# Moving a kernel's scratch writes to another engine's DMA queue and re-placing its weight loads and top layers

## The diff under test

- The entries are written by ACT's queue, in one DMA with both whole copies (`twice`), at a place in ACT's program; the steps 0 and 1 ahead of the loop, step s+2 in iteration s. SyncE's queue keeps the reads.
- The extra fields of the next group are gathered and written two steps ahead of the group.
- Three of the four loads of `w1` go out ahead of the first read; the other weights go out at steps 1, 4, 6 and 8.
- The top layers use a free half of layer 2's bank in place of `x1_ps`, are spread over other steps (`TOPS`), and the last three blocks of pair 2 stand behind the last step's layer 1.
- TensorE runs 5 small matmuls at each filling place in steps 0 to 7 where there is no layer 2.
- VectorE spreads step s-1's turned fields between chunks 1 and 2 of step s, not at the end of step s-1; the turn itself stands one chunk earlier.

```diff
-AGAIN_P = 96
-ROWS = NM + AGAIN_P * SLOTS // STEP
+ROWS = NM + MAIN
...
+TOPS = [((0, 1), {12: 4, 16: 3}), ((2, 3), {20: 4, 24: 3}), ((4, 5), {28: 4}), ((6,), {}), ((7,), {})]
...
         def top_bank(u, i):
-            return products[i % 2][:, 0:GB] if TOPS[u][1] is None else x1_ps[:, 0:2 * GB]
+            n = len(TOPS[u][0]) * GB
+            return products[i % 2][:, 0:n] if i >= sum(TOPS[u][1].values()) else l2_ps[:, 2 * GB:2 * GB + n]
...
         def _(sp):
-            def write(s):
-                at = s % SCRATCH
-                main = emb[:, s % EMBS, :, :].rearrange("p j d -> p (j d)")
-                sp.wait_ge(gathered[s % EMBS], 16 * SLOTS * (s // EMBS + 1))
...
             def load(s):
-                sp.wait_ge(written, 16 * WRITES * (s + 1))
+                sp.wait_ge(written, 16 * (s + 1))
                 sp.wait_ge(extra_written, 16 * GROUP * (s // GROUP + 1))
...
+            for i in range(W1_EARLY):
+                load_w1(i)
+            write_extra(0)
             for s in range(STEPS):
-                if s % GROUP == 0:
...
-                    write_extra(s // GROUP)
-                write(s)
                 load(s)
+                if s % GROUP == 2 and s + 2 < STEPS:
+                    write_extra(s // GROUP + 1)
...
         def _(pool):
+            for s in range(STEPS):
...
+                if s % GROUP == 2 and s + 2 < STEPS:
+                    gather_extra(s // GROUP + 1)
+                gather(s)
...
         def _(pe):
...
                     layer2(layer2_in(s), at, at + L2_FIELDS[i])
+                elif s < 2 * GROUP:
+                    keep_busy(5)
...
+            def keep_busy(n):
+                for i in range(n):
+                    nc.tensor.matmul(l2_ps[:, 0:P], eye[:, :], eye[:, :], start=True, stop=True)
...
-            top_layers(3, 0)
+            top_layers(2, 4)
             multiply_layers(end, 0)
-            top_layers(3, 1)
+            top_layers(2, 5)
+            top_layers(2, 6)
             multiply_layers(end, 1)
...
         def _(act):
+            def write(s):
+                entries = emb[:, s % EMBS, :, :].rearrange("p j d -> p (j d)")
+                base = x_d[s % SCRATCH, 0:1, :]
+                twice = bass.AP(base.tensor, base.offset, [[SLOTS * D, P], [NM * COLS, 2], [1, SLOTS * D]])
+                act.wait_ge(gathered[s % EMBS], 16 * SLOTS * (s // EMBS + 1))
+                nc.scalar.dma_start(twice, entries.unsqueeze(1).broadcast_to([P, 2, SLOTS * D])).then_inc(written, 16)
...
-            for c in range(SPLIT):
+            write(0)
+            for c in range(CHUNKS):
+                if c == 3:
+                    write(1)
                 prepare(0, c)
             for s in range(STEPS):
+                end_fill_top(s, 0)
+                end_fill_top(s, 1)
                 prepare(s + 1, 0)
                 copy_x1(s)
                 prepare(s + 1, 1)
...
                 copy_x1t(s)
                 prepare(s + 1, 3)
-                end_fill_top(s, 0)
+                end_fill_top(s, 2)
                 if s:
                     copy_prod(s - 1, 1)
+                if s + 2 < STEPS:
+                    write(s + 2)
                 prepare(s + 1, 4)
...
         def _(dve):
             for s in range(STEPS):
-                for c in range(MULTS):
+                for c in range(CHUNKS):
                     multiply_fields(s, c)
+                    if c == 1 and s:
+                        spread_x(s - 1)
                     if c >= 2:
                         take_low(s, c - 2)
...
-                spread_x(s)
+            spread_x(STEPS - 1)
```

More of the change, by code:

```diff
@@ L53 @@
 LOADS = ((0,), (1, 2), (3, 4), (5, 6))
-SPLIT = 7
-MULTS = SPLIT + (SPLIT < CHUNKS)
 RING = 3
@@ L67, with layer2_in, top_blocks, top_blocks_to @@
 L2_STEP = sum(L2_FIELDS)
-TOPS = [((0, 1), 12), ((2, 3), 20), ((4, 5), 28), ((6,), None), ((7,), None)]
-TOP_BLOCKS = (2, 2, 2, 1)
+TOPS = [((0, 1), {12: 4, 16: 3}), ((2, 3), {20: 4, 24: 3}), ((4, 5), {28: 4}), ((6,), {}), ((7,), {})]
+TOP_STEPS = [(s, u, i) for u, (_, steps) in enumerate(TOPS) for k, s in enumerate(steps)
+             for i in range(sum(list(steps.values())[:k]), sum(list(steps.values())[:k + 1]))]
+def layer2_in(s):
+    return s // GROUP - 1 if s % GROUP and s > GROUP else None
+def top_blocks(s):
+    return [(u, i) for at, u, i in TOP_STEPS if at == s]
+def top_blocks_to(s):
+    return sum(at < s for at, u, i in TOP_STEPS)
 def constants():
@@ L109, in build @@
         z = sb("z", [P, ZS, CHUNKS, COLS])
-        high = sb("high", [P, SPLIT, COLS], F32R)
-        low = sb("low", [P, SPLIT, COLS], F32R)
+        high = sb("high", [P, CHUNKS, COLS], F32R)
+        low = sb("low", [P, CHUNKS, COLS], F32R)
         xb = sb("xb", [P, 2, BLOCKS, OWNERS, NM])
@@ L127, in product @@
         def product(s, c):
-            return products[((SPLIT + 1) * s + c) % RING]
+            return products[((CHUNKS + 1) * s + c) % RING]
         def top_bank(u, i):
-            return products[i % 2][:, 0:GB] if TOPS[u][1] is None else x1_ps[:, 0:2 * GB]
+            n = len(TOPS[u][0]) * GB
+            return products[i % 2][:, 0:n] if i >= sum(TOPS[u][1].values()) else l2_ps[:, 2 * GB:2 * GB + n]
         def top_columns(u):
@@ L174, in build @@
         CONSTS = 2
-        WRITES = 2
+        W1_EARLY = 3
         W1_LOADS, W1_FIELDS = 4, 10
         WEIGHT_LOADS = 7
-        def top_blocks_to(s):
-            return max([MLP * u + sum(TOP_BLOCKS[:s - at]) for u, (_, at) in enumerate(TOPS)
-                        if at is not None and at < s], default=0)
         def load_of(c):
             return next(i for i, chunks in enumerate(LOADS) if c in chunks)
[L188 to L198, removed]
         block = ctx.enter_context(nc.Block())
@@ L229, in load @@
                 if s >= ZS:
-                    sp.wait_ge(made, MULTS * (s - ZS + 1))
+                    sp.wait_ge(made, CHUNKS * (s - ZS + 1))
                     sp.wait_ge(x_turned, s - ZS + 1)
-                    if SPLIT < CHUNKS:
-                        sp.wait_ge(used, MULTS * (s - ZS + 1))
                 sp.dma_start(first[0:K, s % ZS, :], rows_of(s, 0, 0, 1)).then_inc(first_loaded[s % ZS], 16)
@@ L237, in load, with load_w1 @@
                                  rows_of(s, CHUNKS, chunks[0], len(chunks))).then_inc(loaded[s % ZS][i], 16)
+            def load_w1(i):
+                m = slice(i * W1_FIELDS, min((i + 1) * W1_FIELDS, NF))
+                sp.dma_start(w1_sb[:, m, :], w1.rearrange("(m n) o -> n m o", n=NO)[:, m, :]).then_inc(w1_loaded, 16)
             sp.dma_start(idx[:, 0:2, :], ids[:, 0:2, :]).then_inc(ids_loaded[0], 16)
@@ L247, in _ @@
                 sp.dma_start(x_d[i, NF, :].rearrange("(b e) -> b e", e=D), zero[:, :]).then_inc(zeros_written, 16)
+            for i in range(W1_EARLY):
+                load_w1(i)
+            write_extra(0)
             for s in range(STEPS):
-                if s % GROUP == 0:
[L251 to L255, removed]
-                    write_extra(s // GROUP)
-                write(s)
-                load(s)
[L259 to L263, removed]
+                load(s)
+                if s % GROUP == 2 and s + 2 < STEPS:
+                    write_extra(s // GROUP + 1)
+                if s == 1:
+                    for i in range(W1_EARLY, W1_LOADS):
+                        load_w1(i)
+                if s == 4:
                     sp.dma_start(weights[:, WT1_AT:WT2_AT].rearrange("p (c h) -> p c h", h=H1),
@@ L267, in _ @@
                     sp.dma_start(b2_sb[:, :], b2).then_inc(weights_loaded, 16)
-                if s == W1_LOADS + 1:
+                if s == 6:
                     sp.dma_start(weights[:, WT2_AT:WTD_AT].rearrange("p (c h) -> p c h", h=H2),
@@ L271, in _ @@
                     sp.dma_start(wt3_sb[:, :], wt3).then_inc(weights_loaded, 16)
-                if s == W1_LOADS + 2:
+                if s == 8:
                     sp.dma_start(weights[0:ND, WTD_AT:WEIGHTS], wt1d).then_inc(weights_loaded, 16)
@@ L283, in _, with gather_extra @@
         def _(pool):
-            for g in range(GROUPS):
-                pool.wait_ge(ids_ready, min(g + 1, 2))
+            def gather_extra(g):
                 if g >= 2:
@@ L292, in _, with gather @@
                     ).then_inc(extra_gathered[g % 2], 16)
[L293 to L301, removed]
+            def gather(s):
+                if s >= EMBS:
+                    pool.wait_ge(written, 16 * (s - EMBS + 1))
+                for j in range(SLOTS):
+                    at = EXTRA + s % GROUP * SLOTS + j
+                    pool.indirect_dma_start(
+                        emb[:, s % EMBS, j, :], None, tables,
+                        bass.IndirectOffsetOnAxis(ap=rows_at[:, s // GROUP, at:at + 1].bitcast(U32), axis=0),
+                    ).then_inc(gathered[s % EMBS], 16)
+            pool.wait_ge(ids_ready, 1)
+            gather_extra(0)
+            for s in range(STEPS):
```

(129 more changed lines are left out.)

## The program it belongs to

```python
e = jnp.stack([tbl_0[ids[:, 0]], ..., tbl_38[ids[:, 38]]], axis=1)   # (1024, 39, 16)
Xi, res = e, []
for W in (W0, W1):                    # W0 (39*39, 128), W1 (39*128, 128)
    z = jnp.einsum('bmd,bnd->bdmn', e, Xi)
    z = z.reshape(B, D, M0 * Xi.shape[1])
    Xi = jnp.einsum('bdp,po->bod', z, W)
    res.append(Xi)
z = jnp.sum(jnp.concatenate(res, axis=1), axis=-1)                   # (1024, 256)
h = jnp.concatenate([z, dense_ctx], axis=1)                          # (1024, 272)
h = jnp.maximum(h @ W_top1 + b_top1, 0.0)
h = jnp.maximum(h @ W_top2 + b_top2, 0.0)
y = h @ W_top3
```

## The kernel as it stood

| what | value |
|---|---|
| median of 3 runs | 501.05 us (500.89 to 505.14) |
| profiled execution: its time, its span | 498.61 us, 496.8 us |
| PE / PEld busy | 426.2 us (86%) / 328.9 us (66%) |
| DVE / ACT / POOL busy | 312.8 us (63%) / 230.2 us (46%) / 296.0 us (60%) |
| chain that ended last, by engine | DMA 33%, PE 32%, SyncE's queue 21%, POOL 6% |
| chain, largest line | DMA rows<-emb 28% |
| TensorE's mean granted clock | 0.918 of full speed |

### Profiler output for the unedited kernel

The page is one execution under the profiler, slowest core; times in us unless marked ns, Lnnn a source line. Parts: engine busy times, 40 slices in busy tenths (PEclk is TensorE's granted clock), DMA queues, the critical chain, the costliest instruction groups (busy, mean ns, idle before and its releaser), DMA issues.

```text
span 496.8 us, 7541 instructions
## 1 busy us (share of the span) xinstructions
PE 426.2 (86%) x2476; PEld 328.9 (66%) x2476; DVE 312.8 (63%) x487; ACT 230.2 (46%) x437; POOL 296.0 (60%) x316
## 2 busy tenths in 40 slices
PE   7954885578887898869999998799998998999997
PEld 7932554357665676547886776467875885678795
DVE  2054666476677777767668986746689988377000
ACT  1033344344455554545456554534556664255322
POOL 6777777777777777777777777777777500000000
PEclk9977677878999799989999999869999998599999
DMA  3187677867667666666667767676666655550000
GB/s 101 29 215 194 180 171 179 222 187 194 179 161 180 191 168 170 173 182 181 156 169 185 199 164 191 178 191 172 185 185 184 185 179 177 178 167 0 2 1 1
DMA packets 51810, 78.36 MB, mean 158 GB/s; under 512 B 13141, under 2 KB 31066, under 8 KB 51770
## 3 DMA queue, kind: packets, MB, share of 16 engines
q1 hardware_dynamic: 41786, 75.29, 52.0%
q0 software_dynamic: 9984, 2.58, 6.2%
HBM read 73.49 MB, written 4.35 MB: 157 GB/s over the span
## 4 chain that ended last, share of the span: by engine, by line
DMA 33%; PE 32%; SPq 21%; POOL 6%; issue 5%; DVE 2%; ACT 1%; DVEq 0%; ACTq 0%
DMA rows<-emb 28%; SPq L236 10%; PE l_ps L364 8%; POOL emb L298 5%; PE x_ps L313 4%; PE prod_ps L350 4%; PE x_ps L315 3%; PE x_ps L314 3%; DMA z<-rows 3%; SPq L234 3%; SPq L214 3%; SPq L207 3%; PE x_ps L387 2%; PE x_ps L392 2%; DMA emb<-in_tables,rows_at 1%
## 5 line engine op out<-in xcount | busy, mean ns | idle before, releaser
L298 POOL DMA_INDIRECT emb<-in_tables,rows_at x288 | 273.0, 948 | 87.8 <-issue 85.6
L463 ACT CAST high<-products 126x512 fp32r<-126x512 f32 x224 | 132.6, 598 | 161.1 <-DVE products L572 159.9
L572 DVE TENSOR_TENSOR products<-z,first_ps 126x512 f32<-126x512 f32 x224 | 151.2, 694 | 88.3 <-DMA z<-rows 75.6
L585 DVE TENSOR_TENSOR low<-products,high 126x512 fp32r<-126x512 f32 x224 | 148.5, 683 | 14.3 <-ACT high L463 14.3
L313 PE MATMUL x_ps<-high,ws_h 126*128 126x512 f32 x224 | 106.8, 477 | 22.6 <-DVE low L585 18.2
L314 PE MATMUL x_ps<-high,ws_l 126*128 126x512 f32 x224 | 95.3, 426 | 0.0
L315 PE MATMUL x_ps<-low,ws_h 126*128 126x512 f32 x224 | 95.2, 425 | 0.0
L364 PE MATMUL l_ps<-prod,w_sb 128*128 128x128 f32 x624 | 84.3, 281 | 0.0
L313 PEld LDWEIGHTS x_ps<-high,ws_h 126*128 126x128 f32 x224 | 46.5, 207 | 52.7 <-DVE low L585 31.8
L364 PEld LDWEIGHTS l_ps<-prod,w_sb 128*128 128x128 f32 x624 | 75.3, 191 | 6.5 <-issue 6.2
L350 PE MATMUL prod_ps<-xb,x1t 64*128 64x160 f32 x512 | 56.6, 343 | 14.3 <-ACT prod L484 14.3
(11 more groups left out here) (39 smaller groups left out, 191.3 us busy)
## 6 DMA issues: line engine op xcount, KB each, us to landing
z<-rows SPq DMA_DIRECT2D x96, 504.0 KB
first<-rows SPq DMA_DIRECT2D x32, 252.0 KB
z<-rows SPq DMA_DIRECT2D x32, 252.0 KB
emb<-in_tables,rows_at POOLq DMA_INDIRECT x288
rows<-emb SPq DMA_DIRECT2D x32, 72.0 KB
w_sb<-in_w SPq DMA_DIRECT2D x3, 640.0 KB
rows<-emb SPq DMA_DIRECT2D x32, 54.0 KB
weights<-in_wt SPq DMA_DIRECT2D x2, 512.0 KB, 7.8
```

Source lines behind the costliest of these rows:

```text
L298: pool.indirect_dma_start(emb[:, s % EMBS, j, :], None, tables, bass.IndirectOffsetOnAxis(ap=rows_at[:, g, at:at + 1].bitcast(U32), axis=0 ...
L463: nc.scalar.copy(high[0:K, c, :], product(s, c)[0:K, :]).then_inc(split_high, 1)
L572: nc.vector.tensor_tensor(product(s, c)[0:K, :], z[0:K, s % ZS, c, :], first_ps[0:K, :], ALU.mult).then_inc(made, 1)
L585: nc.vector.tensor_tensor(low[0:K, c, :], product(s, c)[0:K, :], high[0:K, c, :], ALU.subtract).then_inc(split_low, 1)
```

## On the chip

The kernel now needs 2.4% more time.

| what | before | after |
|---|---|---|
| median | 500.97 us (498.81 to 505.14) | 512.96 us (511.75 to 516.3) |
| ratio after / before | | 1.024, 95% interval 1.0155 to 1.0325 |
| profiled span | 496.8 us | 509.7 us |
| first read of step 0, of step 6, of step 31 goes out at | 22.48, 114.75, 434.06 us | 22.75, 110.07, 454.90 us |
| a round from step 6 to step 31 | 319.31 / 25 = 12.77 us | 344.83 / 25 = 13.79 us |

The kernel is slower by 12 us; the interval lies above 1, though it leaves open whether the loss is over 2%. The two profiled spans differ by 12.9 us. A round is the time from the first read of one step to that of the next. Three parts make the difference up: the read of step 6 goes out 4.7 us earlier (114.75 - 110.07), the 25 rounds behind it cost 25 x 1.02 = 25.5 us, and the end gives back 7.9 us.

A forecast was written before the change was run, and what follows sets the result against it. Bound by a device-memory round trip of 13.28 us a step; the change closes a new round of 14.4 us, 1.1 us more, 31 times: +35 us, and -4 us at the end, giving 532 us, between 513 and 552.

The forecast's parts named there:

- a new round of reads, products and write: ACT's write for step s+2 waits for step s+1's reads and products, and step s+2's read for that write; +35 us.
- the sum of that round, 14.4 us: Reads 8.0, VectorE 3.4, ACT 1.3 and write 1.7 us together; 1.1 us more than before, 31 times.
- ACT's 1.3 us: In ACT's program ahead of the write: rounding chunk 3, 0.60 us, and copying a product half, 0.71 us.
- from the first read until VectorE starts product 1: Chunks 1 and 2 land 8.0 us after a step's first read goes out.
- VectorE up to the end of product 3: VectorE does products 1, 2 and 3, one difference and the spreading put between them: 3.4 us.
- write until the next read: A write with no reads in front takes 1.7 us until the read behind it goes out.
- The 13.28 us of before: Round of the kernel before, from first reads of steps 0 and 31: 13.28 us, the base for the 1.1 us loss.
- TensorE's clock might fall: TensorE's granted clock may fall with longer waits, widening the range upwards; no size given.
- The end: Behind the last read VectorE is no longer a step behind, but three top-layer blocks move there: -4 us.
- The strongest way to a faster kernel: Reads land much sooner, leaving only the gathers' 12.2 us a step: about 464 us; faster by over 1% 0.09.

## Afterwards

### Why the prediction had the direction and the mechanism, and missed the size

**Main cause, shown.** The new place of the write in ACT's program costs the time. With the write alone put back on SyncE's queue and all else of the change kept, the kernel took 480.2 us; with it on ACT's queue as changed, 513.0 us; on ACT's queue but at the front of the iteration, 470.8 us; one chunk later than changed, 542.3 us in a single run. So it is the place and not the queue. As changed, the write of step s+2 stands behind the rounding of chunk 3 of step s+1, which needs the reads of step s+1, and the reads of step s+2 need the write.

**The forecast.** 532 us, between 513 and 552, slower. The kernel is slower at 512.96 us, by 12 us and not by 31. That a new round of reads, products and write binds from step to step was right. The step that failed is the sum of that round, 14.4 us, which measured (454.90 - 22.75) / 31 = 13.94: over 31 rounds that is 14 of the 18 us by which the forecast was too high. The other 4 are the end. Among the terms it is the one for ACT that was furthest off.

**The term that was mis-sized: ACT's 1.3 us.** The forecast let the write wait until ACT had rounded chunk 3 (0.6 us) and copied a product half (0.7 us), since it stands behind both in the program. The trace shows next to nothing, 0.03 us in the round looked at closely: product 3 ends at 194.13, and the write is issued at 194.16 us, when the rounding starts, 0.48 us before the copy starts. It was so in nearly all steps, with 0.15 us in the mean, and with the write one chunk later it went out with the start of chunk 4's rounding in the same way. The write waited for what the rounding waited for, VectorE's product, and not for the work ahead of it to be done. The Trainium skill, "Perfetto Trace Analysis", sections "DVE / Act Engine Instruction (TENSOR_ADD, Activation, etc)" and "DMA Instruction — HWDGE (DVE, Sync)", describes that order: a compute instruction is pushed to a queue, where it waits, and the sequencer, which fetches the engine's instructions, goes on; a DMA is carried out by the sequencer itself. The trace agrees as to the work ahead, with the 0.48 us above; that the sequencer goes on past a wait it does not show, since the write never left before that rounding had started.

**The other terms of the round.** By the queues' and VectorE's timelines, in the mean of the steps 1 to 30: from the first read until VectorE starts product 1 8.0 us forecast, 7.7 measured; VectorE up to the end of product 3 3.4 and 3.8; write until the next read 1.7 and 2.3. With 1.3 and 0.15 for ACT that is 14.4 and 13.9. The two terms that were too small hid most of ACT's 1.3 us; that the sum is off by only 0.5 is luck in part.

**What it was compared with.** The 13.28 us of before were a mean that held six early rounds of 15.4 us, (114.75 - 22.48) / 6, and 25 rounds of 12.77. As a total it was right, and so it is not why the forecast missed; but the loss does not lie evenly, 1.1 us in each of 31 rounds. In the six early rounds the change gains: they take 14.6 us, near the forecast's 14.4, and the read of step 6 goes out at 110.07 and not at 114.75 us. The 25 rounds behind take 13.79 us and lose 1.02 each. That TensorE's clock might fall did not come: it rose from 0.918 to 0.977.

**The end.** Forecast -4 us, measured -7.9. Before, VectorE began step 31's products 14.4 us after its first read went out (448.46 - 434.06), because it was still at the spreading of the step before, which waited for TensorE; after, 4.65 us. That is 9.75 us back; from there to the end it takes 1.8 us more (50.15 for 48.34), with three blocks of the top layers moved there. VectorE's timeline at the first products of step 31, before (two lines) and after:

```profile
447.74 0.81 DVE L592 TENSOR_TENSOR xb<-products,own 128x624 f32<-128x624 f32 x1 [2.56 <-PE products L334]
448.46 1.88 DVE L572 TENSOR_TENSOR products<-z,first_ps 126x512 f32<-126x512 f32 x3
...
459.55 0.70 DVE L585 TENSOR_TENSOR products<-z,first_ps 126x512 f32<-126x512 f32 x1 [0.68 <-DMA z<-rows]
```

**The rival.** The strongest way to a faster kernel, reads so much sooner that only the gathers' 12.2 us are left, did not come about with this placement, since the next read still waited for the 7.7 us of the reads before it. With the write at the front of ACT's iteration the time came near, 470.8 us, where that way had been priced at 464, but by another way: the gathers had landed 0.95 to 6.6 us before the write from step 7 on, and what was left is a round over two steps of 24.5 us, from the reads of one step through VectorE's last product to the write, and then the reads, of the step after next.

**What stays open.** The terms do not simply add. The spreading between products 1 and 2 lies in the round with 0.8 us, but with it taken out the kernel gained 5 us in all and not 25: the wait for chunk 3 took some 10 of them, and the writes, issued earlier, took longer to land. Which of the other parts makes the 4.5% that the change without the write's move gains was not separated, and neither was what binds in the round over two steps.

### What to carry to other kernels

When a DMA moves into a compute engine's program, write down what the instructions ahead of it wait for, and follow that until it either ends or comes back to the same DMA one iteration later. A transfer that is meant to run ahead must stand ahead of everything that depends on the transfer before it: here the kernel took 471 us with the write at the front of the iteration, 513 with the same write, in the same queue, in its middle, and 542 one chunk on. At the front the way back to the same DMA takes two steps and not one, so that one step's reads overlap the other's products. A sum of changes hides this: the rest gained 4.5%, and only a run with the one part undone showed both.

### What the runs showed of the hardware that was not expected

A DMA issue in ACT's program overtook compute instructions that stand ahead of it: in the kernel after, the write was issued 0.08 to 0.84 us ahead of the start of the copy before it in all 29 steps that have one. It did not overtake without limit: in 27 of the 30 writes of the loop it went out within 0.04 us behind the start of the rounding before that copy, in the other three 0.7 to 1.9 us behind it, never ahead.

How long a write took to land went with how long after the reads it was issued, and not with its queue. In the kernel after, 144 KB written from ACT's queue let the waiting read go out 1.9 to 2.4 us after the write was issued in most steps, but 2.6 to 5 us in a few. With the write at the front of ACT's iteration the same 144 KB took 2.3 and 2.4 us where the write was issued 12.5 and 13.8 us after a first read, and 4.3 to 10.4 us where it was issued 1.8 to 11.2 us after one. With the write on SyncE's queue, right behind the reads, it was 8.01 us in the median. The forecast took the old round to be slow because the write stood behind the reads in the same queue; these landings were as long on a queue of its own.
